# Twelve-layer decoder on one core: encoder experts in blocks by column portion, another order of context loads, and constant matrix products between the attention's own

### What is the reference?

```python
qkv = x @ iw.T + ib
...
scores = jnp.einsum('bhqd,bhkd->bhqk', q, k) / scale
attn = jax.nn.softmax(scores, axis=-1)
o = jnp.einsum('bhqk,bhkd->bhqd', attn, v).transpose(0, 2, 1, 3).reshape(b, s, d)
o = o @ ow.T + ob
x = _layernorm(x + o, n1w, n1b)
ff = jax.nn.relu(x @ l1w.T + l1b) @ l2w.T + l2b
return _layernorm(x + ff, n2w, n2b)
```

### What was edited?

- Encoder mixture: the hardware loop over experts is written out. Weights have two buffers; the first set is asked for during the layer norm of the mixture, each next set during the block behind the attention before. All that follows the attention (output projection, layer norm, feed-forward, layer norm, weighing, and the next expert's query and key projections) is one block, `behind_attention`, in which each engine has a fixed order over the four portions. Some attention buffers are kept over the experts and filled with constants once.
- Self-attention (encoder, causal, rotary): four constant products, one after each step at the end of the pairs.
- 16-head cross attention: its first two context loads move into the layer norm ahead of it; constant products stand between the first tops, and in the last sequence in place of the tops of a next one.
- One-head cross attention: the columns of the first two pairs are loaded in the layer norm ahead of it; the columns of pair n + 2 are asked for before the rows of pair n + 1; three constant products (128 x 384) follow the sums of each pair.

```diff
+class AttentionBuffers:
+    def __init__(self, k, st):
+        self.vin = k.sb(st, "vin", [D, 2, 2, 2, 64])
+        self.p = k.sb(st, "probs", [64 + S, 2, HEADS, 64])
+        self.vs = k.sb(st, "v_rows", [D, 2, 2, HEADS // 2, 2, HD + 1])
-def self_attention(k, qf, kf, vsrc, wv, of, causal=None, bias=None, plus_one=False):
+def self_attention(k, qf, kf, vsrc, wv, of, causal=None, bias=None, plus_one=False, buffers=None, first=True):
...
-                pool.memset(vin[:, :, :, :, S:SP], 0.0).then_inc(zeroed, 1)
+                if first:
+                    pool.memset(vin[:, :, :, :, S:SP], 0.0).then_inc(zeroed, 1)
                 stage(0, 0)
-                pool.memset(p[:, :, :, S:SP], 0.0).then_inc(zeroed, 1)
+                if first:
+                    pool.memset(p[:, :, :, S:SP], 0.0).then_inc(zeroed, 1)
                 stage(1, 1)
...
+                def keep_clock(times):
+                    for _ in range(times):
+                        pe.matmul(k.bank(0), k.ident[:, :], qf[:, 0:CH], start=True, stop=True)
...
                 over_pairs(pe, body, NP)
+                keep_clock(1)
                 turn_out(NP - 2, 0)
+                keep_clock(1)
                 sums(NP - 1, 1)
+                keep_clock(1)
                 turn_out(NP - 1, 1)
+                keep_clock(1)
...
-                dve.memset(k.ps[:, 0:NG, 0:SW], 0.0).then_inc(gap_set, 1)
+                if first:
+                    dve.memset(k.ps[:, 0:NG, 0:SW], 0.0).then_inc(gap_set, 1)
+                else:
+                    dve.sem_inc(gap_set, 1)
                 dve.memset(k.ps[:, O_BANK, 0:HEADS * HO], 1.0).then_inc(gap_set, 1)
-                own(dve.memset(vs[:, :, :, :, :, :], 0.0))
-                for h in range(2):
-                    own(dve.memset(vs[SP * h:SP * (h + 1), :, :, :, h, HD:HO], 1.0))
-                dve.wait_ge(zeroed, 2)
+                if first:
+                    own(dve.memset(vs[:, :, :, :, :, :], 0.0))
+                    for h in range(2):
+                        own(dve.memset(vs[SP * h:SP * (h + 1), :, :, :, h, HD:HO], 1.0))
+                    dve.wait_ge(zeroed, 2)
...
-def cross_attention16(k, qf, wka, wva, of):
+def cross_attention16(k, qf, wka, wva, of, cxt):
...
+                def keep_clock(bank, par, times):
+                    for _ in range(times):
+                        pe.matmul(k.bank(bank, 0, K3), k.ident[:, :], kt[:, par, 0:K3], start=True, stop=True)
                 def body(i, par, b):
                     other = 1 - par
                     rows(b, par)
                     if more(b):
                         tops(b + 1, other, 0)
+                    else:
+                        keep_clock(MAX_BANK, par, 1)
                     scores(b, par, 0)
...
                 for w in range(WAVES):
                     if w == V_WAVE:
                         values(0, 0)
+                        keep_clock(S_BANK, 0, 1)
                     tops(0, 0, w)
+                    keep_clock(S_BANK, 0, 2 if w < WAVES - 1 else 0)
...
-def cross_attention1(k, qf, wka, wva):
+def cross_attention1(k, qf, wka, wva, cxt):
...
                         load_columns(n + 2, par)
-                        sp.wait_ge(sum_ready, n + 1)
+                    if since(n, 1) and before(n, 1 + NB - NP):
+                        sp.wait_ge(sum_ready, n)
                         sp.sem_inc(sp_turns, 1)
-                        load_rows(n + 2, par)
+                        load_rows(n + 1, 1 - par)
                 for n in range(2):
-                    load_columns(n, n)
                     load_rows(n, n)
                 over_later_pairs(sp, body, NP)
...
+                def keep_clock(times):
+                    for _ in range(times):
+                        pe.matmul(k.bank(TURN_BANK, 0, 384), k.ident[:, :], qf[:, 0:384], start=True, stop=True)
...
                         total(i * 64 if par == 0 else i * 64 + 64, n - 1, 1 - par)
+                        keep_clock(3)
...
+        first = []
+        if nheads == 1:
+            cxt = k.sb(st, "ctx_cols", [DA, 2, 2, NK])
+            first = [(cxt[0:DC, b // 2, b % 2, :], k.dram["ctx_t"][b * DA:b * DA + DC, :]) for b in range(4)]
+        elif nheads == HEADS:
+            cxt = k.sb(st, "ctx_cols", [DA, 2, NK])
+            first = [(cxt[0:DC, b, :], k.dram["ctx_t"][b * DA:b * DA + DC, :]) for b in range(2)]
         norm_and_load(k, [
             (wt[:, :, :], k.dram[name + "_w"]),
             (wka[:, :], k.dram[name + "_wk"]),
             (wva[:, :], k.dram[name + "_wv"]),
-            (vec[:, :], k.dram[name + "_b"])])
+            (vec[:, :], k.dram[name + "_b"])] + first)
...
-        wa = k.sb(st, "enc_w", [D, 4 * D])
-        wf = k.sb(st, "enc_ff", [D, PACK])
-        vec = k.sb(st, "enc_vec", [D, 8])
-        tmp = k.sb(st, "weighted", [D, T])
+        wa = k.sb(st, "enc_w", [D, 2, 4 * D])
+        wf = k.sb(st, "enc_ff", [D, 2, PACK])
+        vec = k.sb(st, "enc_vec", [D, 2, 8])
+        tmp = k.sb(st, "weighted", [D, 2, CH])
+        hid = k.sb(st, "hidden", [D, 2, FC, CH])
+        def weights(e):
+            rows = slice(e * D, (e + 1) * D)
+            return [(wa[:, e % 2, :], k.dram["L2f_w"][rows, :]), (wf[:, e % 2, :], k.dram["L2f_ff"][rows, :]),
+                    (vec[:, e % 2, :], k.dram["L2f_vec"][rows, :])]
         norm_and_load(k, [(gwt[:, :], k.dram["L2f_gw"]), (gbt[:, :], k.dram["L2f_gb"]),
-                          (lower4[:, :], k.dram["lower4"])])
+                          (lower4[:, :], k.dram["lower4"])] + weights(0))
...
-        with nc.Fori(0, E) as e:
-            with signals(nc, "weights_in") as (weights_in,), nc.Block() as block:
-                @block.sync
-                def _(sp):
-                    rows = bass.ds(e * D, D)
-                    sp.dma_start(wa[:, :], k.dram["L2f_w"][rows, :]).then_inc(weights_in, 16)
-                    sp.dma_start(wf[:, :], k.dram["L2f_ff"][rows, :]).then_inc(weights_in, 16)
-                    sp.dma_start(vec[:, :], k.dram["L2f_vec"][rows, :]).then_inc(weights_in, 16)
-                    sp.wait_ge(weights_in, 48)
-            qk_projection(k, wa[:, 0:D], wa[:, D:2 * D], k.xn, q, kk, HD ** -0.5, vec[:, 0:1], vec[:, 1:2])
-            self_attention(k, q, kk, k.xn, wa[:, 2 * D:3 * D], o, bias=vec[:, 7:8])
-            with signals(nc, "out_ready", "summed") as (out_ready, summed), nc.Block() as block:
-                @block.tensor
-                def _(pe):
-                    project(pe, k, 0, wa[:, 3 * D:4 * D], o, out_ready)
-
-                @block.vector
-                def _(dve):
-                    for c in range(NCH):
-                        dve.wait_ge(out_ready, c + 1)
-                        dve.scalar_tensor_tensor(out=y[:, ch(c)], in0=k.bank(c), scalar=vec[:, 2:3],
-                                                 in1=k.xn[:, ch(c)], op0=ALU.add, op1=ALU.add).then_inc(summed, 1)
-                    dve.wait_ge(summed, NCH)
-            layer_norm(k, y, y, vec[:, 3:4], vec[:, 4:5])
-            feed_forward(k, wf, y, o, ACT.Relu)
-            layer_norm(k, o, o, vec[:, 5:6], vec[:, 6:7])
-            with signals(nc, "own_s", settle=True) as (own_s,), nc.Block() as block:
-                @block.vector
-                def _(dve):
-                    own = Chain(dve, own_s)
-                    g4 = bcast(gw[:, :].rearrange("p (b e) -> p b e", e=E)[:, :, bass.ds(e, 1)], 2, S)
-                    own(dve.tensor_tensor(tmp[:, :].rearrange("p (b t) -> p b t", t=S),
-                                          o[:, :].rearrange("p (b t) -> p b t", t=S), g4, ALU.mult))
-                    own(dve.tensor_tensor(k.x[:, :], k.x[:, :], tmp[:, :], ALU.add))
+        qk_projection(k, wa[:, 0, 0:D], wa[:, 0, D:2 * D], k.xn, q, kk, HD ** -0.5, vec[:, 0, 0:1], vec[:, 0, 1:2])
+        buffers = AttentionBuffers(k, st)
+        for e in range(E):
+            self_attention(k, q, kk, k.xn, wa[:, e % 2, 2 * D:3 * D], o, bias=vec[:, e % 2, 7:8], buffers=buffers, first=(e == 0))
+            behind_attention(k, wa[:, e % 2, 3 * D:4 * D], wf[:, e % 2, :], vec[:, e % 2, :], hid, tmp,
+                             gw[:, :].rearrange("p (b e) -> p b e", e=E)[:, :, e:e + 1], o, y, q, kk,
+                             weights(e + 1) if e + 1 < E else [], wa[:, (e + 1) % 2, 0:2 * D], vec[:, (e + 1) % 2, 0:2])
+def behind_attention(k, wo, wp, vec, hid, tmp, gates, o, y, q, kk, loads, wqk_next, bqk_next):
+    nc = k.nc
+    square = k.w[4]
+    further = len(loads) > 0
+    OUT, FIRST, SECOND = 0, (6, 7), (4, 5)
+    LN1_AT = (FIRST, SECOND, FIRST, FIRST)
+    LN2_AT = (FIRST, (0, 1), (2, 3), FIRST)
+    NEXT_AT = (4, 5, 0, 1)
...
+        @block.sync
+        def _(sp):
+            for to, what in loads:
+                sp.dma_start(to, what).then_inc(loaded, 16)
+            if further:
+                sp.wait_ge(loaded, 16 * len(loads))
+        @block.tensor
+        def _(pe):
+            def centre1(c):
```

(232 more changed lines are left out.)

14 lines of the change are left out of this document (5 added, 9 removed).

### What did one profiled run look like?

How to read it: one execution, slowest core, us unless ns; L and a number is a source line. 1 busy time by engine, 2 the same in 40 slices (tenths; PEclk the granted TensorE clock), 3 DMA queues, 4 the chain that set the end, 5 groups by cost and what they waited for, 6 DMA issues and landing times. The chain is left out here.

```text
span 4449.9 us, 78711 instructions
## 1 busy us (share of the span) xinstructions
PE 3714.4 (83%) x29083; PEld 2317.9 (52%) x29083; DVE 2334.1 (52%) x4867; ACT 1825.2 (41%) x2753; POOL 1365.1 (31%) x874
## 2 busy tenths in 40 slices
PE   6998983279879999896997899999999678777776
PEld 2676762135457777443553555555656345443444
DVE  3778776722355555225994455555555345543622
ACT  4665650134444444344321334343444255444522
POOL 0554540000020000002662567666666312210200
PEclk8999985589989999898997899999999699888878
DMA  2222210001003332110000000000000000000075
GB/s 53 67 68 58 73 42 0 0 32 52 29 24 86 87 83 58 66 39 14 0 1 18 17 16 21 16 21 16 21 16 11 9 7 0 7 7 4 3 190 153
DMA packets 51588, 165.22 MB, mean 37 GB/s; under 512 B 18842, under 2 KB 20701, under 8 KB 51341
## 3 DMA queue, kind: packets, MB, share of 16 engines
q1 hardware_dynamic: 51469, 163.69, 13.3%
HBM read 162.41 MB, written 1.22 MB: 37 GB/s over the span
## 5 line engine op out<-in xcount | busy, mean ns | idle before, releaser
L1257 DVE TENSOR_REDUCE max_parts<-ps 112x3 f32<-112x1500 f32 x256 | 440.5, 1721 | 519.5 <-PE ps L1107 519.5
L1051 POOL TENSOR_TENSOR added_probs<-added_probs,probs_t 125x1792 f32<-125x1792 f32 x128 | 509.5, 3980 | 59.4 <-ACT probs_t L1234 49.9
L1234 ACT ACTIVATE probs_t<-ps 125x1792 f32<-125x1792 f32 x192 | 319.4, 1664 | 476.7 <-PE ps L1133 476.7
L1107 PE MATMUL ps<-keys_t,q_masked 32*112 32x500 f32 x1536 | 285.5, 630 | 54.3 <-DVE max_parts L1257 41.5
L1130 PE MATMUL ps<-q_masked,keys_t 32*125 32x224 f32 x3072 | 302.2, 375 | 3.0 <-ACT neg_max_rows L1227 0.5
L397 POOL MEMSET vin<- 128x64 f32 x6 | 0.9, 152 | 979.9 <-SPq L365 979.9
L1740 ACT ACTIVATE hidden<-ps,expert_w 128x448 f32<-128x448 f32 x272 | 172.1, 633 | 240.1 <-PE ps L1711 217.1
L2407 POOL TENSOR_SCALAR scores<-scores,top 112x1500 f32<-112x1500 f32 x32 | 178.0, 5563 | 301.6 <-DVEq L2632 301.6
L1133 PE MATMUL ps<-neg_max_rows,ones 1*125 1x224 f32 x3072 | 265.9, 356 | 0.0
L2147 POOL TENSOR_TENSOR faded<-state,work 128x256 f32<-128x256 f32 x112 | 125.4, 1120 | 446.7 <-issue 353.2
L1711 PE MATMUL ps<-x_norm,expert_w 128*128 128x448 f32 x544 | 220.5, 550 | 15.7 <-DMA expert_w<-in_L0f_e 8.1
(11 more groups left out here) (440 smaller groups left out, 7596.9 us busy)
## 6 DMA issues: line engine op xcount, KB each, us to landing
ctx_t<-in_ctx_t SPq DMA_DIRECT2D x64, 562.5 KB, 4.3
ctx_cols<-in_ctx_t SPq DMA_DIRECT2D x64, 562.5 KB, 6.1
ctx_r<-in_ctx_r SPq DMA_DIRECT2D x64, 509.2 KB
ctx_rows<-in_ctx_r SPq DMA_DIRECT2D x32, 509.2 KB
gate_rows<-gates_l SPq DMA_DIRECT2D x16, 896.0 KB, 5.3
expert_w<-in_L0f_e SPq DMA_DIRECT2D x9, 514.5 KB, 3.6
expert_w<-in_L1f_e SPq DMA_DIRECT2D x8, 514.5 KB, 3.7
ctx_r<-in_ctx_r SPq DMA_DIRECT2D x64, 59.1 KB
```

What stands on the lines that cost most here:

```text
L1051: pool.tensor_tensor(added[:, :, :, :], before, pt[:, u % 3], ALU.add).then_inc(units_added, 1)
L1107: mm = pe.matmul(k.bank(MAX_BANK + i % 3, 0, K3, p1=R), qm[group(g), par, at:at + R], kt[group(g), par, c * K3:(c + 1) * K3], start=True, ...
L1234: act.activation(pt[:, u % 3], score_banks(), ACT.Exp).then_inc(exp_done, 1)
L1257: dve.tensor_reduce(parts[:, par, 3 * w:3 * w + 3], k.ps[0:R, MAX_BANK:MAX_BANK + 3, 0:K3], AX.X, ALU.max).then_inc(tops_read, 1)
```

### How fast was the old version?

| | before |
|---|---|
| median of 3 runs | 4464.83 us (4439.46 to 4467.45) |
| the profiled execution | 4451.72 us, its span 4449.9 us |
| granted TensorE clock, mean | 0.905 |
| TensorE matmuls (PE) busy | 3714.4 us, 83% of the span |
| VectorE (DVE) busy | 2334.1 us, 52% |
| ScalarE (ACT) busy | 1825.2 us, 41% |
| GpSimd (POOL) busy | 1365.1 us, 31% |
| HBM read | 162.41 MB |

### Faster or slower?

New time over old: 0.9749, so faster.

| | before | after |
|---|---|---|
| median | 4460.47 us (4 runs; with the experiments 4460.53 in 7 runs and 4450.62 in 13) | 4342.49 us (4339.81 to 4344.98, 4 runs) |
| ratio to before, 95% interval | | 0.9749 [0.9721, 0.9777] |
| the profiled execution, its span | 4451.72 us, 4449.9 us | 4339.81 us, 4338.0 us |
| granted TensorE clock, mean | 0.905 | 0.928 |

A forecast was written before the change was run, and what follows sets the result against it. Bounds: the encoder's chain of blocks behind attention, with TensorE idle between, and loads in the one-head attention. Encoder and kin 80, one-head 25, 16-head 18: 123 us off 4464.83, 4 more allowed: 4338 us, range 4290 to 4388.

The forecast's parts named there:

- The encoder's passages: Encoder, last attention normalisation to next expert's first row maximum: 60 us instead of 80; three passages save 60 us.
- The passage without a next expert: Encoder, the last passage behind an attention: saves about 10 us.
- the stretch from the mixture's first load to the first row maximum: Start of the encoder mixture: weights loaded earlier for the first expert save 5 us.
- High clock held at the ends of self-attentions by constant products: Ends of all self-attentions: the held clock saves 5 us, counted within 80 us for the encoder and its kin.
- The 4 us added at the end of the sum: Allowance of 4 us more for smaller memsets and block ends, on top of 123 us.
- The one-head attention, 25 us: One-head attention, taken as bound by its loads: 18 us from asking columns before rows, 7 from early first columns.
- 18 us to the order of the loads: One-head attention, columns before rows: transfer share rises to 0.95, 118 us fall to 104; 18 us with the stage's rest.
- 7 us to the first columns loaded early: One-head attention: first columns, their load hidden in the layer norm, give another 7 us.
- Constant products "mostly fill waits": One-head attention: the added constant products mostly fill waits; no separate size given.
- The 16-head attention, 18 us: 16-head attention: faster waves of tops, loads asked earlier and an end at higher clock save 18 us.
- A wave of row maxima: 16-head attention: a wave of tops, 2.02 us plus 1.83 waiting, gets some 1 us shorter, for each of eight waves.
- The feared stall on the banks: Strongest opposite case: constant products and written-out experts delay real products, the new block's orders stall on banks; 4500 us.

### Why was the prediction right, and where a term missed?

The forecast was 4338 us; the kernel took 4342.49 us. The main cause of the gain is the joined block behind the encoder's attention: with the old separate blocks put back, but weights early and constants kept, the kernel took 4385.88 us, 43 us more. Behind it stand the order of the loads in the one-head attention (that alone took its stage from 210.4 to 184.6 us), the weights asked early, the attention's buffers filled once and the clock in the encoder's passages (together 24.7 us, not measured one by one; at the step to the next expert TensorE stood 14.4 to 15.5 us before, and 9.2 with the old blocks and early weights), and the constant products in the 16-head attention (1100.5 us without them, 1089.0 with them).

- **The encoder's passages, from one expert's attention to the next: held, in the mechanism too.** I counted 60 products of 448 columns at the high rate, 45 us, and estimated 7 us for chain and bubbles and 8 us for the ends, and forecast 60 us for 80. Three passages took 59.2, 62.0 and 60.8 us; in the first the products spanned 51.6 us, with 4.6 us of standing among them, and 7.6 us lay around them. With separate blocks the products spanned 67.0 us. The passage without a next expert was to save 10 us and saved 10.0 (8.4 by three other traces of the same code); the stretch from the mixture's first load to the first row maximum was to save 5 and fell from 38.5 to 33.8 us.
- **High clock held at the ends of self-attentions by constant products, 5 us beside the passages: mis-sized, nothing shows.** Leaving the constant products out made the encoder's passages 6.7 us longer, but those 60 us had the high clock in them already: I counted it twice. In the rotary attention they bring nothing (129.2 us without, 129.0 to 130.2 with them), and in the stage that holds the causal attention nothing that shows (2402.8 us without, 2397.1 to 2405.5 with them). The 4 us added at the end of the sum for smaller memsets and block ends were likewise inside the passages. The encoder gave 69.3 us (66 to 76 over all pairs of traces), where I had 80 for it and the other self-attentions; besides, its fourth attention took 63.5 us instead of 59.9, by a stretch at the low clock.
- **The one-head attention, 25 us: right in sum (24.9), wrong in its parts.** I gave 18 us to the order of the loads, from a share of the transfer engines of 0.95, which takes 14 us off the 118 that I had looked at and makes 18 only if some 150 of the stage's 210 us are bound by transfers; the share became 1.01 to 1.03, that is busy all of the time, and the order alone brings 25.8. I gave 7 us to the first columns loaded early, in the layer norm ahead; with them loaded late again the stage takes 185.0 us against 185.5, so they bring nothing. I had read the layer norm's block as a place where a load is free, and it is one that waits for its loads: TensorE stands there 8.43 us instead of 3.56. Two errors cancelled, and that is luck.
- **Constant products "mostly fill waits": held, but in the one-head attention they do nothing more.** Without any of them, at a clock of 0.74 to 0.79, the stage takes 185.8 us. Transfers bound it: with the transfer engines busy all of the time, its transfers of 562.5 and 509.2 KB ran at 229 to 245 GB/s in the changed kernel, and the measured rate is the floor here. The Trainium skill, "DMA: Bandwidth & Descriptors", section "Bandwidth", has 341 GB/s for a transfer of 1 MB and 138 for one of 64 KB, over 128 partitions and issued from GpSimd. The rates here, of transfers issued by SP, lie between these two.
- **The 16-head attention, 18 us: held by the two traces (18.6), but partly scatter.** A second trace of the same stage with the old code took 1102.6 us instead of 1107.6, and against it the gain is 13.6. The constant products are 11.5 of it, about 2 come from loads asked earlier (65.9 us to the first complete maximum in that second trace, 63.6 with early loads and no constant products). A wave of row maxima went from 3.85 to 2.93 us, where I had forecast about 1 us less, and the last sequence from 36.9 to 32.5 us. The stretch from 2415 to 2465 us ran at a mean clock of 0.54 before, mostly the lower of the two levels, and of 0.90 after; without the constant products it was 0.60. So what raised it is that TensorE had products to do while VectorE read the maxima. The Trainium skill, "TensorE: Matmul & The Clock Gate", section "Part 1: The HAM clock gate", says that idleness throttles the array's clock and activity releases it, to two levels, 1.2 and 2.4 GHz; by that rule, this trace agrees.
- **The sum.** The terms came to 127 us; the medians fell by 118, by 108 if the later runs of the kernel before are taken, and the traces by 111.9. So the terms were 9 to 19 us too large, and that the time still lay within 5 us of the forecast is partly luck: the median of before had moved from 4464.83 to 4460.47 us with a fourth run. The feared stall on the banks didn't come: no wait of TensorE inside the joined block was longer than 1.87 us.

The middle of the 16-head attention (first to last complete maximum) takes 988.1 us instead of 994.2. All of it lies in the first of its 31 steps from one complete maximum to the next: 37.3 us before, at a granted clock of 0.72 in its first 18 us, and 31.4 us after, at 1.00. The other trace with the old code has 33.8 us there, and the changed kernel without constant products 33.9. So the products give 2.5 us and the other 3.5 are scatter between executions of the same code.

### What carries over to other kernels?

Count the products of a chain of blocks, take them at the high rate, and hold the sum against the span: where they differ by tens of us, join the blocks and let each engine go on with the next portion. Then look at what loads wait for before anything else is sped up: once the transfer engines are busy all of the time, a higher clock bought with constant products changes nothing. A load put ahead is only free if the block that it is put in doesn't wait for it.

### What did the runs show of the hardware?

A stretch at the low clock can come in the midst of dense work. In the changed kernel's trace, in the fourth attention (its columns as before):

```profile
3884.00:3900.00 16.00, 14.86 (x171) 11.76 (x172) 8.40 (x12) 9.29 (x18) 4.54 (x9) 0.58 0.01 2
3900.00:3915.00 15.00, 14.32 (x274) 11.64 (x274) 12.29 (x18) 12.36 (x29) 6.39 (x13) 1.00 0.00 1
```

TensorE had stood 4.76 us ahead of this attention, as ahead of the second and third of the changed kernel (4.77 and 4.50 us), which ran at full pace. This attention took 63.5 us, the three others 60.0 to 60.1; in the traces of five other kernels with the same code in the encoder's attention the longest was the fourth once (61.8 us), the first twice (63.2 us without constant products and 63.5 with the separate blocks), and in two none was over 60.2 us. That is a part of the scatter of the encoder's span, 506.6 to 514.0 us, and as large as some terms that I forecast.

GpSimd begins its first copy in each later attention of the changed kernel 1.5 us after VectorE's first memset. With the separate blocks ahead of the attention, and the same memsets left out, it begins with it (kernel after, then that run):

```profile
3635.09 0.18 DVE L540 MEMSET ps<- 128x144 f32 x1 [0.78 <-PEq L1969]
3636.58 0.28 POOL L391 COPY q_staged<-work 128x112 f32<-128x112 f32 x1 [66.91 <-issue]
...
3659.20 0.18 DVE L540 MEMSET ps<- 128x144 f32 x1 [0.68 <-DVE work L640]
3659.23 0.28 POOL L391 COPY q_staged<-work 128x112 f32<-128x112 f32 x1 [80.39 <-SPq L373]
```

So the late start goes with the joined block and not with the memset of GpSimd that was left out. TensorE, which waits for GpSimd there, stands 4.77 us at this step against 2.81, and 1.5 of the 2 us are this delay. What holds GpSimd up is open.
